# First-stage weights of the second quarter: their load moved from SyncE's queue to ScalarE's

### What does this kernel compute?

```python
x = x + (einsum('btc,oc->bto', x, W_base) + b_base
         + 2.0 * einsum('bter,eor,be->bto', einsum('btc,erc->bter', x, As), Bs, cond_8))
e = argmax(cond_8, axis=-1)                      # one expert of 8 for each sample
up   = einsum('bsd,bhd->bsh', x, W_up[e])   + b_up[e]
gate = einsum('bsd,bhd->bsh', x, W_gate[e]) + b_gate[e]
x = x + einsum('bsh,bdh->bsd', silu(up) * gate, W_down[e]) + b_down[e]
```

### What does the change do?

Piece 2 of the first stage's weights is no longer issued by SyncE between the second and the third piece of x. ScalarE issues it instead, directly behind piece 0 and ahead of its first activation. The bytes, the destination, the semaphore and the order in which the pieces are used stay.

```diff
             for k in range(KD):
                 sp.dma_start(xk(xg[0], k), xk(x_t[0], k)).then_inc(x_first[k], 16)
-                load_l0(k + 1)
+                if k != 1:
+                    load_l0(k + 1)
             load_l0(KD + 1)
...
             act.dma_start(l0_raw[:, l0_piece(0)], l0_w[:, l0_piece(0)]).then_inc(l0_loaded[0], 16)
+            act.dma_start(l0_raw[:, l0_piece(2)], l0_w[:, l0_piece(2)]).then_inc(l0_loaded[2], 16)
             act.wait_ge(one_ready, 1)
             nc.scalar.activation(one[:, 0:1], one[:, 1:2], ACT.Silu).then_inc(one_used, 1)
```

### What did one profiled run look like?

How to read it: one execution, slowest core, us unless ns; L and a number is a source line. 1 busy time by engine, 2 the same in 40 slices (tenths; PEclk the granted TensorE clock), 3 DMA queues, 4 the chain that set the end, 5 groups by cost and what they waited for, 6 DMA issues and landing times.

```text
span 663.0 us, 11227 instructions
## 1 busy us (share of the span) xinstructions
PE 657.1 (99%) x2888; PEld 541.3 (82%) x2888; DVE 366.3 (55%) x505; ACT 299.7 (45%) x434; POOL 54.3 (8%) x109
## 2 busy tenths in 40 slices
PE   8999999999999999999999999999999999999997
PEld 5888888888888888888888888888888888888886
DVE  4878887652257364736334636334748494635634
ACT  5222333322366354636334635335557574536533
POOL 0000000003002100200000300000303030100000
PEclk9999999999999999999999999999999999999999
DMA  8487988738968955786335885335889899743332
GB/s 284 126 253 247 306 268 267 214 122 256 335 219 273 304 179 177 259 287 190 111 111 174 277 278 172 111 111 191 288 274 369 293 355 327 250 154 117 105 119 86
DMA packets 79907, 146.49 MB, mean 221 GB/s; under 512 B 7185, under 2 KB 44818, under 8 KB 77970
## 3 DMA queue, kind: packets, MB, share of 16 engines
q1 hardware_dynamic: 60528, 82.73, 39.3%
q0 software_dynamic: 13888, 54.53, 24.6%
q10 hardware_dynamic: 5474, 9.06, 3.9%
HBM read 104.35 MB, written 41.94 MB: 221 GB/s over the span
## 4 chain that ended last, share of the span: by engine, by line
PE 98%; DMA 1%; SPq 0%; ACT 0%; DVE 0%; issue 0%
PE bank L990 33%; PE bank L992 33%; PE bank L991 33%; DMA l_raw<-l_w 1%; SPq L232 0%; DVE l_lo L765 0%; ACT l_hi L451 0%; SPq L229 0%; ACT row L557 0%
## 5 line engine op out<-in xcount | busy, mean ns | idle before, releaser
L514 ACT ACTIVATE bank<-bias 128x512 f32 (+1 forms) x128 | 76.6, 600 | 99.3 <-DVE hidden L859 74.9
L990 PE MATMUL bank<-w_hi,x_split_even 128*128 128x512 f32 x256 | 99.6, 389 | 0.0
L991 PE MATMUL bank<-w_lo,x_split_even 128*128 128x512 f32 x256 | 99.6, 389 | 0.0
L992 PE MATMUL bank<-w_hi,x_split_even 128*128 128x512 f32 x256 | 99.6, 389 | 0.0
L990 PE MATMUL bank<-w_hi,x_split_odd 128*128 128x512 f32 x256 | 99.6, 389 | 0.0
L991 PE MATMUL bank<-w_lo,x_split_odd 128*128 128x512 f32 x256 | 99.6, 389 | 0.0
L992 PE MATMUL bank<-w_hi,x_split_odd 128*128 128x512 f32 x256 | 99.6, 389 | 0.0
L990 PE MATMUL bank<-w_hi,hid_split 128*128 128x512 f32 x240 | 93.4, 389 | 0.0
L991 PE MATMUL bank<-w_lo,hid_split 128*128 128x512 f32 x240 | 93.4, 389 | 0.0
L992 PE MATMUL bank<-w_hi,hid_split 128*128 128x512 f32 x240 | 93.4, 389 | 0.0
L530 ACT ACTIVATE hid_split<-late 128x1024 fp32r<-128x1024 f32 x30 | 31.9, 1062 | 131.7 <-PE bank L992 77.3
(11 more groups left out here) (118 smaller groups left out, 879.2 us busy)
## 6 DMA issues: line engine op xcount, KB each, us to landing
raw<-l_w POOLq DMA_DIRECT2D x42, 512.0 KB, 5.7
raw_late<-l_w POOLq DMA_DIRECT2D x42, 512.0 KB, 8.8
late<-hid_scratch SPq DMA_DIRECT2D x124, 128.0 KB, 2.9
nat_scratch<-turned SPq DMA_DIRECT2D x32, 256.0 KB, 4.8
bias<-l_b POOLq DMA_DIRECT2D x8, 1024.0 KB, 6.9
hid_scratch<-late SPq DMA_DIRECT2D x16, 512.0 KB, 3.6
row<-nat_scratch SPq DMA_DIRECT2D x32, 256.0 KB, 3.1
out<-row SPq DMA_DIRECT2D x32, 256.0 KB, 2.1
```

The source lines that it names most:

```text
L514: nc.scalar.activation(q_ps[q][:, :], bias[:, bass.ds((run % 2) * BIAS + q * N, N)], ACT.Copy).then_inc(q_seeded, 1)
L990: nc.tensor.matmul(dst, still_hi, moving_hi, start=first and not onto, stop=False, skip_group_check=onto)
L991: nc.tensor.matmul(dst, still_hi, moving_lo, start=False, stop=False, skip_group_check=onto)
L992: return nc.tensor.matmul(dst, still_lo, moving_hi, start=False, stop=last, skip_group_check=onto)
```

### How fast was the old version?

| what | value |
|---|---|
| time, median of 3 runs | 664.83 us (664.44 to 665.03) |
| time of the profiled execution | 664.68 us |
| its span | 663.0 us |
| TensorE matmuls (PE), busy | 657.1 us, 99% |
| VectorE (DVE), busy | 366.3 us, 55% |
| ScalarE (ACT), busy | 299.7 us, 45% |
| granted TensorE clock, all 40 slices | 9 of 9 tenths or more |
| DMA traffic | 146.49 MB, mean 221 GB/s |

### What did the forecast say?

TensorE was taken as the bound, 99% busy. Up to 0.6 us gained at the second quarter, against 0.4 to 0.6 us delay of the first, left 0.3 us: 664.83 - 0.3 = 664.5 us, range 663.6 to 666.0.

### Did it help?

Change in run time: +0.22%.

The changed kernel takes 666.43 us, median of 22 runs (664.75 to 671.08), against 664.94 us (664.2 to 665.62) for the kernel before: ratio 1.0022, 95% interval 1.0013 to 1.0032. It is 1.5 us slower, where 0.3 us less was forecast, and lies outside the range of 663.6 to 666.0.

The account below looks back on a forecast made before the run.

Parts of the forecast that it names:

- What bounds the kernel: Whole span: TensorE bounds the kernel, busy for 99% of it; nothing later has slack to eat a shift.
- The wait that the change aims at: TensorE's idle time ahead of the second quarter, 8.81 to 9.76 us; the earlier load gains at most about 0.6 us.
- the weights can't be used before ScalarE has rounded x's second piece: Second quarter's weights: ScalarE rounds x's second piece until 7.41 us, so their rounding starts at about 7.4, not 8.02.
- The delay of x's first piece: Start of the first quarter: 320 KB alongside delays the first matmul and the quarter's end by 0.4 to 0.6 us.
- The pace of the first matmuls: First quarter, strongest way to slower: x 1 us late, TensorE idle, half pace, about 666.5 us; slower overall 0.13.

### Why was the prediction wrong?

**What bounds the kernel: right.** TensorE is the bound, and a shift of its first matmuls passes to the end. The changed kernel was traced twice. In the second trace it lagged 1.85 us when the first group of samples was finished, and the span is 1.9 us longer.

**The wait that the change aims at: right, and gone.** The idle 0.95 us ahead of the second quarter's matmuls does not occur in either trace of the changed kernel. That the weights can't be used before ScalarE has rounded x's second piece was right as well.

**The delay of x's first piece: the step that failed.** The change issues 320 KB of weights, needed only for the second quarter, on ScalarE's queue at 1.35 us, while SyncE's queue is still moving the first piece of x. The prediction put the delay that this causes at 0.4 to 0.6 us for the first matmul, an estimate that it did not work out from rows. The one figure that it gave for the DMA engines, 84% busy from 5 to 9 us, is from a stretch in which x's first piece had long landed (by 4.14 us); from 3 to 4 us, when it was moving, they had no room left (SyncE's queue alone counts 112%). ScalarE took the piece up at 6.13 and 5.86 us in the two traces and not at 4.14, and the first real matmul came at 6.91 and 6.64 us and not at 4.92: 1.7 to 2.0 us. The moved load stood in a queue of its own, behind 128 KB only, beside the queue with x's first piece in it, and got most of the DMA engines' time: from 3 to 4 us SyncE's queue moved 0.07 MB instead of 0.34, while 50 packets of the moved load took 77% of it.

Three variants, each traced once, bear on this. With the load almost as early (1.64 us) but on SyncE's own queue, behind x's first piece, ScalarE took the piece up at 3.92 us and the kernel took 664.80 us (664.61 before). Issued on ScalarE's queue at 3.09 us, it did not delay the piece either (3.94 us); the load itself then came later, and the kernel took 665.46 us. With only half of it, 160 KB, issued early on ScalarE's queue, the piece was taken up at 4.68 us and the kernel took 664.55 us. So it takes both, the second queue and the early time.

The Trainium skill, in "DMA: Bandwidth & Descriptors", section "Queues, rings and completion order", says that each DMA engine takes turns between the queues that have work for it, a packet at a time. The traces agree roughly in the microsecond from 3.5 to 4.5 us: in the first the engines carried 87 packets of SyncE's queue and 80 of ScalarE's, in the second 126 and 94. In the first, that was 0.05 MB of the one queue and 0.19 MB of the other. Not everything is explained by bytes: by 5 us SyncE's queue had moved 0.34 MB, more than the 0.26 MB of x's first piece, and yet the piece landed only at 6.11. What held its last packets back was not looked into.

**The pace of the first matmuls: named as the way to slower, with too small a chance.** The prediction said that x might land a microsecond late, that TensorE would then stand idle behind its warm-up and run the first quarter at half pace, for about 666.5 us. This is what the second trace shows, and not the first, in which the matmuls were fast behind a wait of 1.79 us. In the second, the matmuls behind 1.52 us of idleness stood 0.43 us apart until 9.8 us and 0.23 us apart from 10.1 on. The warm-up had run at 0.43 us, too, so the pace did not fall in the gap: it had not yet risen. The first eight matmuls behind the gap took 3.63 us (6.64 to 10.27 in the chain of work), against 2.27 us in the first trace: 1.36 us more. Filling the idle stretch and nothing else, with 14 warm-up matmuls for 8, brought the median from 666.75 to 665.48 us, with x's piece just as late in the traces of the two (taken up at 5.86 and 5.82 us).

**The main cause, in one sum.** The late first piece of x is the cause: it starts TensorE 1.7 to 2.0 us late, and in one of the two traces at half pace as well. Of the 1.82 us by which the changed kernel's median exceeded that of the kernel before in the direct comparison (666.75 against 664.93), 1.27 us go when TensorE is kept busy through the gap, so they are the slow matmuls behind it; the other 0.55 us remain. In two of the three traces with fast matmuls the late arrival, less the saved wait, costs 0.72 us at the end of the first group. In the third, one with the gap filled, x's first piece came earliest (5.44 us) and the cost is 0.27 us. Both have one root: the second queue let 320 KB of weights for later pass the 256 KB of x that TensorE needed first.

What stays open: the first trace of the changed kernel showed fast matmuls after 1.79 us of idleness, and lost 0.86 us in two steps far behind instead, at about 170 us and at about 563; at the second, TensorE waited 0.4 us for VectorE's low half of the expert stage's hidden values. One trace with the gap filled had such a wait of 1.1 us at the first of these places, another none. Whether the shifted start makes such waits likelier wasn't settled.

### What carries over to other kernels?

A queue of one's own for a load is a way past whatever the other queue is moving: before giving a later-needed transfer a second queue, look at which earlier-needed one is still in flight, and if there is one, queue the transfer behind it or issue it once that has landed. Price the first arrival first; here the 0.95 us saved at the second quarter did not pay for the 1.7 to 2.0 us lost at the first. Where a warm-up runs ahead of the real work, its length belongs to the arrival of the first operand, and has to be looked at again whenever that moves: a gap of 1.5 us behind it cost more here than the late data itself.

### What did the runs show of the hardware?

- The delay grows with the bytes on the second queue: 160 KB delayed ScalarE's use of x's first piece by 0.54 us (one trace), 320 KB by 1.30 to 1.99 us (four traces, two of them with the longer warm-up). Whether it is more than in proportion, the single trace with 160 KB can't tell.
